# GpSimd's loops over layer 0's batches and pairs of heads, written out

### What does this kernel compute?

```python
Q = (query @ Wq.T + bq).reshape(b, s, h, dh).transpose(0, 2, 1, 3)   # K and V alike
scores = jnp.einsum('bhqd,bhkd->bhqk', Q, K) / np.sqrt(dh)
x = scores.transpose(0, 2, 1, 3).reshape(b * s, h, s)
x = lax.conv_general_dilated(x, conv_w, window_strides=(1,), padding=[(1, 1)], ...)   # 16 -> 16 heads, 3 taps
x = x + conv_b[None, :, None]
scores = x.reshape(b, s, h, s).transpose(0, 2, 1, 3)
weights = jax.nn.softmax(scores, axis=-1)
out = jnp.einsum('bhqk,bhkd->bqhd', weights, V).reshape(b, s, e)
return out @ Wo.T + bo
```

### Which lines change?

Two hardware loops of GpSimd become loops of the program that writes the kernel: the four turns over batches, and the seven turns over pairs of heads in each. The operations, their order, their tiles and the semaphores are unchanged. `b` and `pair`, and so the counts of the waits and the column of V, are then constants.

```diff
-            with pool.Fori(0, B) as b:
+            for b in range(B):
                 pool.wait_ge(s_v, b * 4 + 4)
                 tick(1)
                 split_v(b, 0, 0)
                 convolve_keys(b, 1, 1)
-                with pool.Fori(0, H0 // 2 - 1) as pair:
+                for pair in range(H0 // 2 - 1):
                     for i in range(2):
                         prepare_head(b, pair * 2 + i, i, True)
                 prepare_head(b, H0 - 2, 0, False)
```

### Where does the old version spend its time?

One profiled execution on the slowest core, in us unless ns is written; L12 is line 12 of the kernel. 1 busy time (PEld: TensorE's weight loads), 2 busy tenths in 40 slices (PEclk: granted clock), 3 DMA queues, 4 the chain that ended last, 5 costly groups with the idle time before them and its releaser, 6 DMA issues.

```text
span 3173.1 us, 57121 instructions
## 1 busy us (share of the span) xinstructions
PE 2828.0 (89%) x20504; PEld 2195.7 (69%) x20504; DVE 2325.6 (73%) x4314; ACT 1977.3 (62%) x2607; POOL 1938.6 (61%) x1380
## 2 busy tenths in 40 slices
PE   7999998999998999999999986988888885699993
PEld 4777776777776777776777764655555654688993
DVE  4788887888887888887888873576767765466665
ACT  4788875888875888876888861444443332456651
POOL 3999992999973999965999950111311312577772
PEclk9999999999999999999999997999899996799996
DMA  5999996999996999985998983001110001766665
GB/s 148 184 200 195 199 198 138 199 199 198 196 199 137 199 163 159 156 152 107 159 159 158 158 153 106 7 14 41 46 42 7 28 7 52 244 206 212 212 207 188
DMA packets 1211809, 454.49 MB, mean 143 GB/s; under 512 B 1076832, under 2 KB 1184376, under 8 KB 1211584
## 3 DMA queue, kind: packets, MB, share of 16 engines
q1 hardware_dynamic: 1203776, 431.62, 64.9%
q0 software_dynamic: 7808, 19.86, 1.8%
HBM read 113.22 MB, written 69.71 MB: 58 GB/s over the span
## 4 chain that ended last, share of the span: by engine, by line
POOLq 36%; POOL 16%; issue 16%; PE 16%; DVE 6%; DMA 4%; ACT 3%; DVEq 1%; SPq 1%; ACTq 0%
POOLq L657 18%; POOLq L652 11%; POOL work L651 5%; POOL split L663 5%; POOLq L670 4%; PE pv_bank L945 4%; DMA expert_results_scratch<-work,to_row 3%; PE score_c L957 3%; PE pv_bank L1002 2%; POOL split L724 2%; PE score_c L1019 2%; POOL pool_tick L639 1%; POOL expert_results_scratch L735 1%; POOLq L672 1%; PE score_a L905 1%
## 5 line engine op out<-in xcount | busy, mean ns | idle before, releaser
L849 PE MATMUL score_a<-split 128*128 128x512 f32 x2064 | 520.4, 401 | 21.7 <-POOL split L663 10.8
L849 PE MATMUL score_b<-split 128*128 128x512 f32 x2064 | 515.8, 399 | 16.4 <-POOL split L663 10.8
L849 PE MATMUL score_c<-split 128*128 128x512 f32 x2016 | 505.0, 400 | 18.7 <-POOL split L663 15.7
L651 POOL TENSOR_SCALAR work<-work,filt_h 128x1024 f32<-128x1024 f32 x180 | 512.5, 2847 | 10.2 <-issue 10.2
L849 PEld LDWEIGHTS score_a<-split 128*128 128x128 f32 x2064 | 377.5, 190 | 100.3 <-POOL split L663 12.9
L849 PEld LDWEIGHTS score_b<-split 128*128 128x128 f32 x2064 | 375.6, 188 | 92.4 <-POOL split L663 12.9
L705 POOL TENSOR_TENSOR work<-work,bqkvu_row 128x1024 f32<-128x1024 f32 x32 | 78.0, 2436 | 585.5 <-ACT work L1196 585.5
L849 PEld LDWEIGHTS score_c<-split 128*128 128x128 f32 x2016 | 367.4, 189 | 92.0 <-POOL split L663 17.8
L864 PEld LDWEIGHTS pv_bank<-V_head,arena 128*128 128x128 f16 x4096 | 227.1, 95 | 140.3 <-issue 134.5
L653 POOL TENSOR_TENSOR hT<-hT,work 128x1024 f32<-128x1024 f32 x128 | 306.3, 2393 | 14.1
L864 PE MATMUL pv_bank<-V_head,arena 128*128 128x49 bf16 x4096 | 282.0, 186 | 8.5 <-DMA arena<-work 8.4
(11 more groups left out here) (310 smaller groups left out, 6609.4 us busy)
## 6 DMA issues: line engine op xcount, KB each, us to landing
work<-in_L_ffn_W_dram SPq DMA_DIRECT2D x117, 512.0 KB, 4.4
routed_rows_scratch<-blank SPq DMA_DIRECT2D x288, 130.0 KB, 2.9
work<-routed_rows_scratch SPq DMA_DIRECT2D x39, 260.0 KB, 2.8
arena<-work SPq DMA_TRANSPOSE x512, 4.4
X<-in_L_attn_query_dram SPq DMA_DIRECT2D x8, 512.0 KB, 6.5
heads_scratch<-work SPq DMA_DIRECT2D x4, 1024.0 KB, 5.4
arena<-heads_scratch SPq DMA_DIRECT2D x8, 512.0 KB, 3.8
arena<-in_L_attn_query_dram SPq DMA_DIRECT2D x8, 512.0 KB, 7.4
```

The source lines that it names most:

```text
L651: nc.gpsimd.tensor_scalar(tap, K_raw[:, c, t:t + S], filt_h[i][:, c, t:t + 1], None, ALU.mult)
L849: last = mm(scores[lt % 3][:, ks], w[:, c, q], k[i][:, c, ks], start=(c == 0 and w is Q_hi and k is Kt_hi), stop=(c == C - 1 and w is Q_lo))
```

### What were the times without the change?

| | before |
|---|---|
| median time | 3,183.18 us |
| profiled execution, its time | 3,174.82 us |
| its span | 3,173.1 us |
| TensorE matmul busy | 2,828.0 us (89%) |
| VectorE busy | 2,325.6 us (73%) |
| ScalarE busy | 1,977.3 us (62%) |
| GpSimd busy | 1,938.6 us (61%) |
| TensorE, in 40 slices (tenths) | 7999998999998999999999986988888885699993 |
| GpSimd, in 40 slices | 3999992999973999965999950111311312577772 |
| DMA, in 40 slices | 5999996999996999985998983001110001766665 |
| instruction queues' transfers | 143 of 2.34 MB and 82 of 0.67 MB in all |

### What happened to the run time?

The kernel needs nearly the same time, 0.42% less.

The changed kernel takes 3,169.72 us (median of 6 runs, 3,160.6 to 3,172.32), against 3,182.41 us of the kernel before in the same runs (3,176.47 to 3,187.53). The ratio is 0.9958, with a 95% interval of 0.9943 to 0.9973: 12.7 us faster by the medians, 9 to 18 us by the interval.

What follows compares the result with a forecast made beforehand. The prediction took GpSimd to bound layer 0's attention, with TensorE about 0.6 us a head behind. Edges, 8.4 us, plus register arithmetic, 7 us, gave 15 us saved and 3,168 us, range 3,154 to 3,178 us.

Steps and rivals of the forecast that it cites:

- GpSimd sets the pace of the attention: Layer 0's attention: GpSimd waits for no other engine inside heads and limits by about 0.6 us a head over TensorE.
- The price of an edge: Gap before GpSimd's key split over a pair-loop edge: 0.30 us extra for each of 28 edges, 8.4 us.
- The register arithmetic: GpSimd's surplus before computed waits: about 0.23 us a head, 14 us in 60 heads, of which half, 7 us, was taken.
- the 37 us that TensorE has in hand: TensorE's waits for low key splits, 37.3 us over 60 heads; being larger, they put all 15 us on the path.
- The sum, 15 us: Layer 0's attention: 8.4 us for edges plus 7 us for register arithmetic, all taken off the kernel's time.
- Late code: Layer 0's attention: straight code arriving late costs 0.5 us a head, 30 us, giving 3,198 us; chance of slower 0.05.

### Why was the prediction right in its size, and which steps missed?

**GpSimd sets the pace of the attention, with TensorE 0.6 us a head behind: right.** Two heads (a pair) took 53.54 us of GpSimd before, and it waited for no other engine inside them but for 1.8 us in two places; the prediction said never. With only the loop over pairs put back in hardware the kernel was as slow as before (ratio 0.9996, interval 0.9987 to 1.0006); with only the loop over batches put back it was as fast as the changed one (0.9964, 0.9951 to 0.9977). **The main cause of the gain is therefore the hardware loop over pairs of heads, which GpSimd no longer runs.** Its edge lengthened the gap before a key split (GpSimd's subtraction that leaves the low part of the filtered keys) from 0.28 to 0.58 us, 28 times, and arithmetic on the pair's number cost another 0.11 us a head. Without that loop a pair takes 53.19 us where the batches still loop and 53.29 us where nothing does. That the branch alone would have been enough was not tested. The 0.6 us fits as well: with ScalarE's copy moved out of GpSimd's way in the changed kernel, a pair came down to 52.71 us, 0.4 us a head below the kernel before, with the tiles' spacing of 3.27 us allowing 52.3 us.

**The price of an edge, 0.30 us by 28, 8.4 us: right.** From the tick (a tiny product on GpSimd) behind a head's two splits to the next head's first split, the head with an edge became 0.57 us shorter and the one without 0.27 us, so the edge had cost 0.30 us. The traced attention became 7.2 us shorter with both loops written out and 7.5 us with the pairs alone, but that is no measure of this price, as more than the edges was freed and a part of it given back. The Trainium skill, Advanced Engine Details and Errata, section Control Flow Timing, puts a compare-and-branch at about 108 ns. The trace has 0.30 us for the whole edge, and no run here takes it apart.

**The register arithmetic, half of 14 us taken: mis-sized, and the step behind it failed.** The prediction halved the surplus before computed waits to 0.12 us a head, in case a wait on a semaphore (the signal by which one engine tells another that its data is ready) has a price of its own. All of it went: from that tick to the next split, a head without a loop edge fell from 21.92 to 21.65 us, 0.27 us, where the term had 0.12 us, and more than the 0.23 us that the gaps had been read as. GpSimd alone was freed by 0.84 us a pair, 23.5 us in 28 pairs, against the 15 us of the sum.

**All of the freed time on the path, since it is less than the 37 us that TensorE has in hand: wrong.** The prediction looked at who waits for GpSimd, and not at whom GpSimd would begin to wait for. Its second key split needs ScalarE's high copy (the rounded high part) of the same keys, which stands behind the exponential of the head's sixth score tile; and the head's tiles start only when GpSimd's split before has given TensorE the low keys. That ring, from one second split to the next, took 26.6 us a head in the changed kernel, whatever GpSimd saved between its splits. Before, that copy ended just ahead of its need, by about 0.1 us in a head without a loop edge and 0.4 us in one with it, in the two heads read. After, GpSimd waits for it 49 times, 13.6 us in all against 1.8 us before, and the stretches of a pair's two heads from the first split to the tick behind the second take 0.55 us longer. Against the kernel with only the pairs written out, writing out the batches as well freed another 0.33 us a pair on GpSimd, and 0.36 us returned as waiting. TensorE was not the limit: its matmuls still waited 29.2 us for the splits. With that copy moved about 1 us earlier on ScalarE in the changed kernel, the kernel took 3,156.1 us, and the waits of TensorE's matmuls for the splits fell from 29.2 to 8.8 us. The same move in the kernel before changed nothing (3,181.6 us, ratio 0.9999, interval 0.9989 to 1.0009).

**The sum, 15 us, and the time, 3,168 us, against 3,169.72 us: close, and in part by luck, because two misses offset each other.** More was freed than was summed, 23.5 us against 15 us, and more than half of it was given back. The traces give 7 to 8 us for the attention (0.29 us in 28 pairs is 8.1 us), the medians 12.7 us with an interval of 9 to 18 us; against the 23 later runs of the kernel before, 3,180.43 us, the difference of the medians is 10.7 us. What the medians have over the traces is not tied to any part of the change. Behind the attention, from the first addition of layer 1's biases to the end of the span, the traces of six kernels with the same code there took 1,187.1 to 1,193.8 us in no order that fits their changes, and this scatter of 6.7 us is nearly as large as the traced gain.

**Late code, that is, instructions that GpSimd would have to wait for now that its stream runs straight on, which would have made the kernel slower: it did not come.** 12 more transfers of instructions (82 to 94) brought the straight code in, and GpSimd's longest unexplained pauses between its heavy operations went from 0.2 to 0.5 us in a few places. The Trainium skill, Runtime: NRT & Kernel Launch, section Instruction fetch mechanics, says that a sequencer fetches its next block of straight code by its own DMA queue while it executes the present one. By that rule the transfers would be hidden, and the trace agrees but for 1.0 us at most: with the DMA engines eight tenths busy or more in most slices of the attention, that is what the additional pauses before GpSimd's multiplications and additions of the filter make in all (10.2 to 10.6 us and none to 0.6 us). No run shows what they wait for.

### What carries over to other kernels?

Where one engine sets the pace with another close behind, price a hardware loop's edge and each computed wait by the gaps in its timeline, not by busy time: 0.3 us at each of GpSimd's 28 edges was 8 us of 3,182. Before the freed time is credited, look at every semaphore that the faster engine waits on and find when its producer is done, and what that producer is tied to; here 0.55 of 0.84 us a pair went to a copy whose place in ScalarE's order nobody had needed to care for. If the producer sits behind another operation, moving it is worth trying together with the change, as either alone can look like much less.

### What did the runs show that had not been expected?

- The two improvements depend on each other: the earlier copy on ScalarE gave nothing with the loops in hardware and 15.6 us of traced attention with them written out.
- The kernel with the batches in a loop and the pairs written out fetched more code than the one with everything written out: the smaller instruction queue shows 103 transfers (0.84 MB) against 94 (0.77 MB), and 82 before. Going back over a body of a quarter of the code, four times, did not save transfers. It cost nothing that these times show; each turn began with a wait for the batch's V, 57 us on the average, which may have hidden it, but no run tests that.
- Waits on a computed count cost 0.06 to 0.12 us more than constant ones, each, behind a drain (0.20 to 0.28 us against 0.14 to 0.16 us), although nothing else held the engine.
- In the kernel before, ScalarE's copy came only about 0.1 us ahead of its need in a head without a loop edge (it ended at 640.79 us, GpSimd's first split at about 640.9 us), while a wait for it showed in 2 heads of 60. That a wait is absent from a profile says nothing of how near it is.
